# Rows of every weight chunk dealt to all experts and all blocks, with one spread product of weights and one of mask a group

**Profiler page.** One profiled execution on the slowest core, in us unless ns is written; L12 is line 12 of the kernel. 1 busy time (PEld: TensorE's weight loads), 2 busy tenths in 40 slices (PEclk: granted clock), 3 DMA queues, 4 the chain that ended last, 5 costly groups with the idle time before them and its releaser, 6 DMA issues.

```text
span 86.1 us, 1302 instructions
## 1 busy us (share of the span) xinstructions
PE 81.3 (95%) x350; PEld 63.8 (74%) x350; DVE 65.6 (76%) x215; ACT 57.8 (67%) x129; POOL 43.6 (51%) x49
## 2 busy tenths in 40 slices
PE   5999999899999999999999999998999999999960
PEld 4747778576788888887888688885788888687950
DVE  0046799998999989997397897877897395983980
ACT  0568989997894686657998384789707874338600
POOL 7419795489792996659698769142540000000000
PEclk9999999999999999999999999999999999999999
DMA  0899950000000000000000000000000300200015
GB/s 19 199 343 399 403 210 0 0 0 4 0 0 8 4 0 0 0 0 0 0 0 0 0 0 8 0 4 0 0 0 0 122 0 0 92 30 0 8 61 183
DMA packets 2743, 4.51 MB, mean 52 GB/s; under 512 B 433, under 2 KB 1329, under 8 KB 2737
## 3 DMA queue, kind: packets, MB, share of 16 engines
q1 hardware_dynamic: 2160, 4.00, 12.8%
q10 hardware_dynamic: 576, 0.43, 1.7%
HBM read 3.38 MB, written 1.05 MB: 51 GB/s over the span
## 4 chain that ended last, share of the span: by engine, by line
PE 75%; DVE 8%; ACT 7%; DMA 5%; issue 2%; DVEq 0%
PE bank L930 12%; PE bank L932 11%; PE bank L931 11%; PE bank L1019 5%; PE bank L1014 5%; PE bank L1013 5%; DMA x_raw<-x_t 5%; PE bank L1056 5%; PE bank L1003 4%; PE bank L1067 3%; PE bank L1073 3%; PE bank L1068 3%; ACT own L344 2%; DVE gu L619 2%; ACT x_hi L319 1%
## 5 line engine op out<-in xcount | busy, mean ns | idle before, releaser
L237 POOL TENSOR_TENSOR h_lo<-h,h_hi 128x512 fp32r<-128x512 f32 x19 | 24.5, 1300 | 10.5 <-ACT h_hi L365 10.4
L930 PE MATMUL bank<-x_hi,win_hi 128*128 128x512 f32 x36 | 14.4, 401 | 0.3 <-DVE gu L619 0.3
L356 ACT ACTIVATE act_g<-bank 128x512 f32<-128x512 f32 x20 | 11.8, 597 | 3.7 <-PE bank L932 3.4
L931 PE MATMUL bank<-x_hi,win_lo 128*128 128x512 f32 x36 | 14.1, 392 | 0.0
L365 ACT ACTIVATE h_hi<-h 128x512 fp32r<-128x512 f32 x20 | 12.6, 630 | 2.3 <-DVE h L627 2.2
L932 PE MATMUL bank<-x_lo,win_hi 128*128 128x512 f32 x36 | 14.1, 391 | 0.0
L393 ACT ACTIVATE r_hi<-bank 128x512 fp32r<-128x512 f32 x16 | 9.2, 597 | 5.0 <-PE bank L1056 4.2
L636 DVE SCALAR_TENSOR_TENSOR r_lo<-bank,r_hi 128x512 fp32r<-128x512 f32 x16 | 10.7, 683 | 2.2 <-ACT r_hi L393 2.2
L627 DVE TENSOR_TENSOR h<-bank,gu 128x512 f32<-128x512 f32 x16 | 10.9, 683 | 0.9 <-PE bank L1003 0.9
L619 DVE TENSOR_TENSOR gu<-bank,act_g 128x512 f32<-128x512 f32 x16 | 10.8, 677 | 0.5 <-ACT act_g L356 0.5
L930 PEld LDWEIGHTS bank<-x_hi,win_hi 128*128 128x128 f32 x36 | 6.8, 188 | 3.2 <-issue 2.1
(11 more groups left out here) (122 smaller groups left out, 165.6 us busy)
## 6 DMA issues: line engine op xcount, KB each, us to landing
x_raw<-x_t SPq DMA_DIRECT2D x4, 256.0 KB, 6.6
sel_sb<-select SPq DMA_DIRECT2D x1, 768.0 KB, 7.2
out<-x_raw SPq DMA_DIRECT2D x3, 256.0 KB, 2.1
w_raw<-w_t SPq DMA_DIRECT2D x2, 256.0 KB, 7.9
win_raw<-w_in ACTq DMA_DIRECT2D x3, 128.0 KB, 4.5
wdn_raw<-w_down SPq DMA_DIRECT2D x1, 320.0 KB, 7.7
win_raw<-w_in SPq DMA_DIRECT2D x2, 128.0 KB, 4.2
out<-x_raw SPq DMA_DIRECT2D x2, 128.0 KB, 2.0
```

What stands on the lines that cost most here:

```text
L237: p.tensor_tensor(h_lo[g % 2][:, c, :], h[g % 2][:, c, :], h_hi[g % 2][:, c, :].bitcast(f32), ALU.subtract).then_inc(h_lo_ready, 1)
L356: a.activation(act_g[:, c, :], g_bank(g, c)[:, :], ACT.Prelu, alpha=LEAK).then_inc(gate_ready, 1)
L930: t_.matmul(dst, w_hi, m_hi, start=True, stop=False)
L931: t_.matmul(dst, w_lo, m_hi, start=False, stop=False)
```

**Timings so far.**

| what | value |
|---|---|
| time, median of 3 runs | 88.72 us (88.67 to 88.73) |
| the profiled execution's own time | 88.1 us |
| its span in the profile | 86.1 us |
| PE busy, matmuls | 81.3 us (95%), 350 |
| DVE busy | 65.6 us (76%) |
| ACT busy | 57.8 us (67%) |
| POOL busy | 43.6 us (51%) |
| last stores, 128 KB each, from issue to landing | 2.0 us |

**Computes.**

```python
logits = (x @ wt.T + repeat(cond @ wg.T, 128)) / 2        # 16 conditions, 128 tokens each
w      = top-2 softmax weights of logits, normalised       # [N, 8]
y      = sum_e w[:, e] * ((leaky(x @ w_gate[e]) * (x @ w_up[e])) @ w_down[e])
y     += (leaky(x @ sw_gate) * (x @ sw_up)) @ sw_down
mask   = top-4 of softmax(y @ w_router + b_router)         # [N, 16], 0 or 1
h      = relu(y @ w1.T + b1)                               # [N, 512]
out    = x + (h * repeat(mask, 32)) @ w2.T + b2
```

**Modification.** Rows of the expert weights are permuted on the host so that every chunk of 128 rows holds 16 rows of each of the 8 experts, and rows of the hidden layer so that every chunk holds 8 rows of each of the 16 blocks. All four chunks of a group then need the same spread weights and the same spread mask, so one matmul a group makes each, in place of four. The mask is 0 or 1 and multiplied by a new DVE operation, `chosen`, which also adds the hidden bias; ACT copies the spread mask, and for three groups the spread weights, to SBUF. Six of sixteen `times_weight` and the four `relu_low` of group 2 go to POOL (the latter with one more ACT relu each). The condition is a per-partition bias of the copy of the router's logits. The order of the calls is new on every engine.

```diff
-        sel_sb = sb("sel_sb", [128, SEL_COLS])
+        sel_sb = sb("sel_sb", [128, 256])
+        ON_POOL = frozenset((g, c) for g in (1, 2, 3) for c in (3, 4))
+        R_POOL = frozenset({(2, 0), (2, 1), (2, 2), (2, 3)})
...
         # POOL
+            def times_weight(g, c):
+                pool.wait_ge(w_all_ready, copies(g))
+                pool.wait_ge(gu_done, MC * g + c + 1)
...
+                p.tensor_tensor(h[g % 2][:, c, :], gu[g % 2][:, c - 1, :], w_all[g % 2][:, :], ALU.mult)\
+                    .then_inc(h_pool_done, 1)
+            def relu_low(f, c):
...
+                p.tensor_tensor(r_lo[:, c, :], r_full(f, c), r_hi[:, c, :].bitcast(f32), ALU.subtract)\
+                    .then_inc(r_pool_ready, 1)
...
         # ACT
-                    last = a.activation(to[quadrant(q), :, :], logits[quadrant(q), :, quadrant(q)], ACT.Copy)
+                    last = a.activation(tile(own1, g)[quadrant(q), :], tile(l1_bank(g), q)[quadrant(q), :], ACT.Identity,
+                                        bias=cond_b[quadrant(q), g:g + 1])
...
             def relus(f, c):
-                act.wait_ge(z_ready, FC * f + c + 1)
+                act.wait_ge(t_done, FC * f + c + 1)
+                if (f, c) in R_POOL:
...
+                    a.activation(r_full(f, c), z_bank(f, c)[:, :], ACT.Relu).then_inc(r_ready, 1)
+                    act.wait_ge(r_ready, pool_lows(f, c))
...
-                a.activation(r_hi[:, c, :], z_bank(f, c)[:, :], ACT.Relu).then_inc(r_hi_ready, 1)
+                a.activation(r_hi[:, c, :], r_full(f, c) if (f, c) in R_POOL else z_bank(f, c)[:, :],
+                             ACT.Relu).then_inc(r_hi_ready, 1)
...
+            def keep_weights(g):
+                act.wait_ge(w_spread, g + 1)
...
+                a.activation(w_all[g % 2][:, :], spread_bank[:, :], ACT.Copy).then_inc(w_all_ready, 1)
+            def keep_mask(f):
+                act.wait_ge(m_spread, f + 1)
...
+                a.activation(mask[f % 2][:, :], spread_bank[:, :], ACT.Copy).then_inc(mask_ready, 1)
...
         # DVE
+            def chosen(f, c):
+                dve.wait_ge(z_ready, FC * f + c + 1)
+                dve.wait_ge(mask_ready, f + 1)
+                v.scalar_tensor_tensor(z_bank(f, c)[:, :], z_bank(f, c)[:, :], b1_sb[:, c:c + 1], mask[f % 2][:, :],
+                                       ALU.add, ALU.mult).then_inc(t_done, 1)
...
         # DVE, the end of its list
             pick(3, 11)
-            relu_low(2, 2)
-            relu_low(2, 3)
+            chosen(2, 2)
+            chosen(2, 3)
+            result(1)
+            chosen(3, 0)
+            chosen(3, 1)
+            chosen(3, 2)
+            chosen(3, 3)
             relu_low(3, 0)
             relu_low(3, 1)
             relu_low(3, 2)
...
         # PE
-            def give_condition():
...
-                t_.matmul(given, ones[:, :], bdiag[:, :, :], start=True, stop=True).then_inc(given_ready, 1)
...
-            def weight(g, c):
...
-                t_.matmul(w_bank[:, :], sel_w[:, (c - 1) * 128:c * 128], group(w_row, g),
-                          start=True, stop=True).then_inc(wb_ready, 1)
+            def weights(g):
...
+                t_.matmul(spread_bank[:, :], sel_w, group(w_row, g), start=True, stop=True).then_inc(w_spread, 1)
+            def masks(f):
+                pe.wait_ge(pen_row_ready, f + 1)
+                if f < GROUPS - 1:
+                    pe.wait_ge(w_all_ready, copies(min(f + 1, GROUPS - 1)))
+                    pe.wait_ge(h_done, dve_units(min(f + 1, GROUPS - 1), EC))
+                else:
+                    pe.wait_ge(mask_ready, f)
+                t_.matmul(spread_bank[:, :], sel_p, pen_row[f % 2][:, :], start=True, stop=True).then_inc(m_spread, 1)
...
-            def penalise(f, c):
...
-                t_.matmul(z_bank(f, c)[:, :], sel_p[:, c * 128:(c + 1) * 128], pen_row[f % 2][:, :],
-                          start=False, stop=True).then_inc(z_ready, 1)
...
     def columns(w):
-        return arr(w).transpose(1, 0, 2).reshape(D, E * M)
+        return arr(w).reshape(E, D, EC, 128 // E).transpose(1, 2, 3, 0).reshape(D, E * M)
+    def by_block(a):
+        return a.reshape(NB, FC, 128 // NB, -1).transpose(1, 2, 0, 3).reshape(HID, -1)
```

More of the change, by code:

```diff
@@ L18 @@
 LEAK = 0.01
-WT, WR, B2, BR, WG, COND, EYE, QUAD, IOTA, SMALL_COLS = (
-    sum((E, NB, 1, 1, E, B, B, 4, E)[:i]) for i in range(10))
+WT, WR, B2, BR, B1, WG, COND, QUAD, IOTA, SMALL_COLS = (
+    sum((E, NB, 1, 1, HID // 128, E, B, 4, E)[:i]) for i in range(10))
 Q = 32
 QUADS = 128 // Q
-SEL_W, SEL_P, LAST_B1, SEL_COLS = (sum((EC * 128, HID, HID)[:i]) for i in range(4))
 def build(nc: bass.Bass, x_t, w_in, w_down, w1_t, w2_t, small, select, out):
@@ L67, in build @@
         pen_turn = [sb(f"pen_turn{i}", [128, TG * Q]) for i in range(2)]
-        sel_w = sb("sel_w", [128, EC * 128], f32r)
+        sel = sb("sel", [128, 256], f32r)
+        sel_w, sel_p = sel[:, 0:128], sel[:, 128:256]
         w_row = sb("w_row", [128, N_TOK], f32r)
         spare = sb("spare", [128, HID])
-        b1_hi = spare[:, :].bitcast(f32r)
-        sel_p = sb("sel_p", [128, HID], f32r)
         pen_row = [sb(f"pen_row{i}", [128, TOKENS], f32r) for i in range(2)]
         warm = sb("warm", [128, 128], f32r)
+        w_all = [sb(f"w_all{i}", [128, TOKENS]) for i in range(2)]
+        mask = [sb(f"mask{i}", [128, TOKENS]) for i in range(2)]
         h = [sb(f"h{i}", [128, MC, TOKENS]) for i in range(2)]
@@ L95, in build @@
         own1, tok1 = w_turn, spare.rearrange("p (t e) -> p t e", e=Q)
-        own2, tok2 = [sb(f"own2{i}", [128, TG, Q]) for i in range(2)], sb("tok2", [128, TG, Q])
+        own2, tok2 = [sb(f"own2{i}", [128, TG * Q]) for i in range(2)], sb("tok2", [128, TG, Q])
         mx2, z2, rz2 = (sb(n, [128, TG]) for n in ("mx2", "z2", "rz2"))
@@ L105, in build, with group @@
         y_bank, o_bank = bank[6], bank[7]
+        def group(t, g):
+            return t[:, g * TOKENS:(g + 1) * TOKENS]
         def scratch(at, tiles, n):
@@ L111, in build @@
         at_wide = 16
-        at_thin = at_wide + 3 * TILES * E
-        first, v2, given = (scratch(at_wide + i * TILES * E, TILES, E) for i in range(3))
+        at_thin = at_wide + 2 * TILES * E
+        first, v2 = (scratch(at_wide + i * TILES * E, TILES, E) for i in range(2))
+        given = o_bank[:, 0:B]
         mx1, rank1, m2nd, rank2 = (o_bank[:, at_thin + i * TILES:at_thin + (i + 1) * TILES] for i in range(4))
@@ L137, in l1_bank, with pool_units, dve_units, pool_lows @@
             return bank[(5, 4)[g % 2]]
-        PART1 = (slice(0, TG), slice(TG, TILES))
-        STEPS1, STEPS2 = 19, 10
+        ON_POOL = frozenset((g, c) for g in (1, 2, 3) for c in (3, 4))
+        def pool_units(g, c):
+            return sum((i, k) in ON_POOL for i in range(g + 1) for k in range(1, EC + 1) if (i, k) <= (g, c))
+        def dve_units(g, c):
+            return EC * g + c - pool_units(g, c)
+        R_POOL = frozenset({(2, 0), (2, 1), (2, 2), (2, 3)})
+        def pool_lows(f, c):
+            return sum((i, k) in R_POOL for i in range(f + 1) for k in range(FC) if (i, k) <= (f, c))
+        def dve_lows(f, c):
+            return FC * f + c + 1 - pool_lows(f, c)
+        def copies(g):
+            return sum(pool_units(i, EC) > (pool_units(i - 1, EC) if i else 0) for i in range(g + 1))
+        PARTS = ((0, 1), (1, 4))
+        PART1 = tuple(slice(a * TG, b * TG) for a, b in PARTS)
+        STEPS1, STEPS2 = 18, 10
         x_in = [sem(f"x_in{g}") for g in range(GROUPS)]
@@ L250, in spread_weights @@
                     pool.wait_ge(small_in, 16)
-                turned = w_turn[:, g * TG * Q:(g + 1) * TG * Q].rearrange("p (t r) -> p t r", r=Q)
                 own = small_sb[:, QUAD:IOTA]
[L253 to L256, removed]
+                p.tensor_tensor(group(w_row, g).rearrange("p (q r) -> p q r", q=QUADS),
+                                tile(w_turn, g).unsqueeze(1).to_broadcast([128, QUADS, 128]),
+                                own.unsqueeze(2).to_broadcast([128, QUADS, 128]), ALU.mult).then_inc(w_row_ready, 1)
             def pads():
@@ L289, in _ @@
             spread_weights(1)
-            later_low(1)
             h_low(1, 0)
-            spread_weights(2)
+            times_weight(1, 3)
+            times_weight(1, 4)
             h_low(1, 1)
@@ L296, in _ @@
             h_low(1, 4)
-            blocks()
-            spread_weights(3)
             later_low(2)
             h_low(2, 0)
+            spread_weights(2)
+            spread_weights(3)
+            times_weight(2, 3)
             h_low(2, 1)
             h_low(2, 2)
+            times_weight(2, 4)
             h_low(2, 3)
@@ L305, in _ @@
             h_low(3, 0)
+            times_weight(3, 3)
             h_low(3, 1)
+            times_weight(3, 4)
             h_low(3, 2)
             h_low(3, 3)
+            relu_low(2, 0)
+            relu_low(2, 1)
+            relu_low(2, 2)
+            relu_low(2, 3)
```

(223 more changed lines are left out.)

363 lines of the change are left out of this document (165 added, 198 removed).

**Forecast.** The prediction took TensorE to bound the kernel, with VectorE taking over the end: 88.7 us less 5.6 us of products is 83.1 us, and 1.7 us given back at the end makes 84.8 us, range 82.8 to 87.6 us.

**Effect.** The edit cost 5.6% of the run time.

| what | before | after |
|---|---|---|
| time, median | 88.72 us (88.67 to 89.28, 4 runs) | 93.72 us (93.63 to 94.29, 4 runs) |
| ratio, 95% interval | 1 | 1.056 [1.050, 1.062] |
| the profiled execution, its span | 88.1 us, 86.1 us | 93.81 us, 91.8 us |
| PE busy, matmuls | 81.3 us, 350 | 79.4 us, 324 |
| DVE / ACT / POOL busy | 65.6 / 57.8 / 43.6 us | 72.6 / 64.5 / 54.3 us |

The forecast was 84.8 us with a range from 82.8 to 87.6. The last row is worked out from the timelines: a product of 512 tokens follows the one ahead of it after 0.2275 us where nothing waits, one of 256 after some 0.117 us; what is left is TensorE's (PE's) idle time. The products became cheaper by 5.6 us, as meant, and the idle time grew by 10.85 us.

The account below looks back on a forecast made before the run.

Parts of the forecast that it names:

- That TensorE sets the time: TensorE, busy all the time from 30 to 45 us, bounds the kernel; 5.6 us fewer products give 83.1 us if equally packed.
- That VectorE would gain 4.1 us and reach 69.7 us: VectorE gains sixteen `chosen` at 0.683 us and gives ten operations to GpSimd: 4.1 us more, some 69.7 us of work.
- That VectorE's waits would shrink from 13 us to 5: VectorE waited about 13 us from 6 to 84 us before; after the change it was expected to wait about 5 us.
- The rest of the sum: VectorE's end: 69 us of work after 6 us, 2.0 us last store, 2.6 us time to span: 79.6 us plus waits.
- 2.6 us between time and span: Term of VectorE's sum to 79.6 us: 2.6 us allowed between the time and the span.
- 4.6 us in the sum: What follows VectorE's end in its sum: 2.0 us of last store and 2.6 us between time and span.
- The end: From turned penalty to last `relu_low`, 5.7 us before, mask's copy and four `chosen` add 2.7 us, with no TensorE work hiding them.
- The way to the other side: Hidden layer's PSUM banks held one operation longer stall TensorE; VectorE waits 10 us, giving 89.6 us; slower had chance 0.06.
- what the change adds (1.7 us forecast: VectorE takes over the end, giving back 1.7 us of TensorE's gain, from 83.1 to 84.8 us.

**Why the prediction was wrong.**

**That TensorE sets the time, so that 5.6 us of products taken away are 5.6 us of time.** This step failed, and it is the main one. TensorE was busy 95% of the span because the old lists had a product ready for nearly every wait, not because the other engines had time to spare. With TensorE's saving alone put into the kernel before (5.9 us of products by their steps, no other engine's work or list touched) the time fell by 1.3 us only, ratio 0.983 [0.972, 0.993], or by 0.6 to 2.5 us by that interval; with the spread products of weights alone taken out (2.7 us) by 0.3 us. The rest turned into idle time of TensorE: 3.2 us of it before, 8.4 with the saving alone, 14.0 with the whole change. The profile before didn't tell: the chain that ended last ran through TensorE for 75% of the span, and such a chain doesn't say how soon the next one would end. With the saving alone it ran through TensorE for 47%, through VectorE for 19% (8 before) and through ScalarE for 16% (7 before). An example is the wait for the last group's y. Before, between the last `down` and the last `router2`, TensorE did eight products from 68.05 to 69.87 us, two of them penalties. Pieces of that chain in the kernel before (start, length, instruction; L1056 makes the penalties, L1028 is `router2`):

```profile
68.05 0.23 PE bank L1056
68.28 0.23 PE bank L1067
...
68.96 0.23 PE bank L1056
...
69.64 0.23 PE bank L1073
69.87 0.23 PE bank L1028
```

After, three products stand there, and TensorE waits 1.2 us for the low part of y.

**That VectorE would gain 4.1 us and reach 69.7 us.** Too low: it measured 72.6. `chosen` took 0.749 us, not 0.683, which is 1.1 us, and the subtraction `d2` took up to 1.13 us in place of 0.224, 1.8 us in all, where GpSimd was at work beside it (below). What else grew and shrank on VectorE about cancels.

**That VectorE's waits would shrink from 13 us to 5.** They measured 10.9 us (83.2 us from 6.0 to 89.2, less 72.3 busy). The rest of the sum closes: 79.6 us plus 2.9 us of work that was missed plus 10.9 us of waits is 93.4 us, against 93.7 measured. (With 5 us of waits it gives 84.6 us, not the 84.8 forecast. Its 2.6 us between time and span sets the median against another execution's span, in one and the same execution they are 2.0 us apart; but all that follows VectorE's end, 4.6 us in the sum, measured 4.4 before and 4.7 after.) The number that was guessed, not read from a row, was the wrong one: here the waits fell by 2 us although TensorE had 5.6 us less to do. Nor did less work on VectorE help: with `chosen` on 16 of 512 tokens VectorE was busy for 7.0 us less, and the time fell by 1.0 us.

**The end.** That the mask's copy and four `chosen` come in between at the end was right: from the last turned mask to the last `relu_low` it took 9.0 us after 5.7, 3.3 us more where 2.7 were forecast. The 2.7 us were the four `chosen` alone; the mask's copy, put at nothing, took 0.6 us.

**The way to the other side.** The prediction gave 6% to a slower kernel, by the hidden layer's banks being held longer. Its price, 10 us of VectorE's waits, was nearly the measured one, but that was luck: its mechanism was the lesser part. Of TensorE's listed waits, only 0.7 us is for `relu_low` to free a bank. The stalls stand in the whole kernel: 4.48 us more idle time of TensorE up to 32 us, 2.27 us from there to 60, 4.10 us behind it (worked out from the timelines, as TensorE's sum in the table of the result).

**The main cause of the 5.0 us.** The products that went were work that TensorE did while it would have waited, and the change put longer rows of calls and more links in front of the products that are left: TensorE's idle time grew from 3.2 to 14.0 us, twice the 5.6 us of products that went. Of the 8.9 us between forecast and measurement, about half is the saving (5.6 us forecast, some 1.3 arrived) and half is what the change adds (1.7 us forecast, 6.2 measured between the saving alone, 87.5 us, and the change, 93.7). The largest two stalls show how: ScalarE copies the logits of three groups one after another ahead of the gates, and TensorE waits first for a bank that the copies must read, then for a gate. The first line is the kernel before, where a row of eight copies took 2.2 us; the others are the changed kernel's (timeline):

```profile
14.01 2.22 ACT L335 ACTIVATE w_turn<-bank 32x128 f32<-32x128 f32 x8
...
13.82 4.47 ACT L378 ACTIVATE w_turn<-bank,cond_b 32x128 f32<-32x128 f32 x12
...
15.42 0.47 PE L1024 MATMUL bank<-x_hi,wt_hl 128*128 128x512 f32 x1 [1.41 <-ACT w_turn L378]
...
18.31 1.08 ACT L399 ACTIVATE act_g<-bank 128x512 f32<-128x512 f32 x2
...
19.54 0.47 PE L1011 MATMUL bank<-x_hi,win_hi 128*128 128x512 f32 x1 [1.36 <-ACT act_g L399]
```

With plain copies without the condition, 0.267 us each in place of 0.359, the time fell by 1.6 us. With nearly all work that the mask, the copies of spread rows and the moves to GpSimd add cut to 16 of 512 tokens, it fell by 1.4 us, and the kernel was still 3.7 us slower than before while VectorE had as much work as before, ScalarE and GpSimd some 2 us more and TensorE's products 5.6 us less. So the amount of new work isn't the main cause; waits of TensorE for calls that stand behind others are. What stays open: if these two gains add up (they weren't tried together), some 3 us of the 6.2 belong to the lists and the added links, and the runs don't part the two. Three other lists of the head gave 94.4, 95 to 96 and 96.8 us, none faster than the change's own, so that a better list would make the change pay was not shown.

**What to carry to other kernels.**

A busy share of 95% tells that an engine always had something to do, not that the rest could go faster without it: before pricing a saving on such an engine, look how late the other engines' chains end beside it, or shorten the work in place in the old lists and time that (here 1.3 us of 5.9). A wait time that is to shrink needs a row that says which wait ends earlier; where there is none, take the waits as they were. In kernels with fixed lists on every engine, count the calls that stand between a result and its reader on the reader's engine, and the products that cover that time, ahead of counting the work.

**What the runs showed of the hardware.**

An operation of VectorE on two operands in SBUF that starts while GpSimd is in the middle of an operation waits that one out here. The same subtraction of 128x64 elements in the changed kernel, first with GpSimd at work until 66.56 us, then with GpSimd idle (timeline):

```profile
64.00 2.56 POOL L267 TENSOR_TENSOR h_lo<-h,h_hi 128x512 fp32r<-128x512 f32 x2
...
65.54 1.10 DVE L733 TENSOR_TENSOR d<-l,mx 128x64 f32<-128x64 f32 x1
...
74.35 0.22 DVE L733 TENSOR_TENSOR d<-l,mx 128x64 f32<-128x64 f32 x1
```

The slow one ends 0.08 us behind GpSimd's operation. Where the subtraction started 0.02 us ahead of GpSimd's operation (kernel before, at 33.13 us), it took 0.224 us. The Trainium skill (GPSIMD Engine Reference, section Specifications) lists GpSimd's SBUF interfaces as shared with VectorE and names instructions with two SBUF inputs among those that contend; the trace agrees: 1.10 us against 0.22. The four subtractions took 2.7 us in place of 0.9 before, so more work on GpSimd can come back in part on VectorE.

A copy of 32x128 elements from PSUM took ScalarE 0.359 us with a bias for each partition and 0.267 us as a plain copy (groups of instructions, changed kernel, then without the condition):

```profile
L378 ACT ACTIVATE w_turn<-bank,cond_b 32x128 f32<-32x128 f32 x16 | 5.7, 359 | 0.5 <-PE bank L1025 0.3
...
L376 ACT ACTIVATE w_turn<-bank 32x128 f32<-32x128 f32 x16 | 4.3, 267 | 1.7 <-PE bank L1022 1.5
```

Where an edited list left TensorE with only 0.69 us of busy time in the 3 us from 20 us, and then idle until 24.15 us, its granted clock fell in the next stretch (busy time by stretch, columns as above), and its products followed each other after 0.43 us in place of 0.2275, near the lower of its two levels (1.2 and 2.4 GHz):

```profile
20.00:23.00 3.00, 0.69 (x2) 0.19 (x1) 1.60 (x5) 1.02 (x2) 1.54 (x1) 1.00 0.00 0
23.00:26.00 3.00, 1.85 (x5) 1.50 (x6) 2.90 (x12) 2.12 (x5) 1.40 (x2) 0.59 0.01 3
26.00:29.00 3.00, 3.00 (x13) 2.42 (x12) 2.90 (x11) 1.42 (x4) 2.38 (x2) 0.84 0.00 0
```
